# A second C product and the skip sum on GpSimd, with 1 + u and 1 - w of the softplus moved there from ScalarE, and buffers shifted by a few elements

## What was changed

GpSimd makes the C products of states 1 and 11. ScalarE writes xc times the skip weight to tmp (4 instructions a chunk), GpSimd adds that to the product of state 1, and TensorE's skip matmuls and the diagonal matrix go away. w = 1 + u and 1 - w become tensor_scalar instructions of GpSimd at states 8 and 10 of the round. Several buffers start 2 elements (8 bytes) later (`sb_apart`), c_wide 3 later, and a block of hs is 388 instead of 385 elements apart. ScalarE's work for the next chunk is partly issued one scan later in a state.

```diff
-POOL_C = 1
+POOL_C = (1, 11)
-ACT_U, ACT_W, ACT_LN, ACT_V = 6, 7, 8, 9
+ACT_U, ACT_LN = 6, 8
+ACT_SKIP = {14: (0, 1), 15: (2, 3)}
+POOL_W, POOL_V, POOL_DELTA, POOL_DU = 8, 10, 11, 12
+        def sb_apart(name, *dims):
...
+            flat = sb(name, [P, APART + size])[:, APART:]      # APART = 2
-        xc = sb("xc", [P, 2, MC, HALF])
+        xc = sb_apart("xc", 2, MC, HALF)
-        tmp = sb("tmp", [P, MC, HALF])
+        tmp = sb_apart("tmp", MC, HALF)
-        b_wide = sb("b_wide", [P, SLOTS, HALF])
-        c_wide = sb("c_wide", [P, HALF])
+        b_wide = sb_apart("b_wide", SLOTS, HALF)
+        c_wide = sb("c_wide", [P, 3 + HALF])[:, 3:]
-        hs = sb("hs", [P, 2, MC, 1 + HALF])
+        hs = sb("hs", [P, 2, MC, HS_PITCH])[:, :, :, 0:1 + HALF]   # HS_PITCH = 388
-        fwd_in = sb("fwd_in", [P, KC, HALF])
-        res_in = sb("res_in", [P, KC, HALF])
+        fwd_in = sb_apart("fwd_in", KC, HALF)
+        res_in = sb_apart("res_in", KC, HALF)
 GpSimd
+            def add_skip(ch):
+                k = POOL_C[0]
+                pool.wait_ge(skip_made.sem, skip_made.at(ch.g, MC))
+                pool.wait_ge(pool_cmul_done.sem, pool_cmul_done.at(ch.g, 1))
+                nc.gpsimd.tensor_tensor(hc[:, k % 2], hc[:, k % 2], tmp[:, :, :], ALU.add)...
+                    if n == 0 and s == POOL_W:
+                        nc.gpsimd.tensor_scalar(delta[:, half], du[:, half], 1.0, 1.0, ALU.add, ALU.mult)...
+                    if n == 1 and s == POOL_V:
+                        nc.gpsimd.tensor_scalar(delta[:, half], delta[:, half], -1.0, 1.0, ALU.mult, ALU.add)...
-                    if s == POOL_C + 2:
-                        times_c(cur)
+                    if s - 2 in POOL_C:
+                        times_c(cur, s - 2)
+                    if s - 2 == POOL_C[0]:
+                        add_skip(cur)
 ScalarE
-                    nc.scalar.activation(delta[:, half], du[:, half], ACT.Identity, bias=1.0)...
-                    nc.scalar.activation(delta[:, half], delta[:, half], ACT.Identity, bias=1.0, scale=-1.0)...
+                    nc.scalar.mul(tmp[:, m, :], xc[:, half, m, :], skip[:, back, m:m + 1])...
 TensorE
-            def begin_y(ch):      # matmuls of skip_diag with xc
```

More of the change, by code:

```diff
@@ L30 @@
 SLOTS = 4
+APART = 2
+HS_PITCH = 388
 PARTS = (64, 0, 32)
@@ L33 @@
 NLOW = DT0 + DTR
-PE_SKIP, PE_LOW = 1, 2
+PE_LOW = 1
 PE_STEP = {3: (0, 1), 4: (2, 3)}
@@ L40 @@
 PE_C_FIRST = range(2, 10)
+PE_X_FIRST = (1,)
 PE_X = {1: (0,), 7: (1,), 8: (2,), 9: (3,)}
@@ L55 @@
 ACT_HALO = 14
-POOL_C = 1
+ACT_SKIP = {14: (0, 1), 15: (2, 3)}
+POOL_C = (1, 11)
 POOL_SUB, POOL_T1 = (6, 14), (8, 10)
-POOL_DELTA, POOL_DU = 11, 12
+POOL_W, POOL_V, POOL_DELTA, POOL_DU = 8, 10, 11, 12
 POOL_NORM, POOL_FINAL = 13, 15
-POOL_TAPS, POOL_SKIP, POOL_ROWS = 3, 7, 11
+POOL_TAPS, POOL_ROWS = 3, 11
 DVE_GATE, DVE_OUT, DVE_ROWS = 1, {6: 0, 7: 1}, 9
@@ L165, in sb @@
             return ctx.enter_context(nc.sbuf_tensor(name, shape, dt))
+        def sb_apart(name, *dims):
+            size = 1
+            for d in dims:
+                size *= d
+            flat = sb(name, [P, APART + size])[:, APART:]
+            return flat.rearrange("p (a n) -> p a n", a=dims[0]) if len(dims) == 2 else \
+                flat.rearrange("p (a b n) -> p a b n", a=dims[0], b=dims[1])
         def sem(name, per, ahead=4):
@@ L188, in mamba @@
         tap_diag = sb("tap_diag", [P, DCONV - 1, MC, P])
-        skip_diag = sb("skip_diag", [P, MC, P])
         xin = sb("xin", [P, MC, DCONV - 1 + HALF])
         halo = sb("halo", [P, 2, MC, DCONV - 1])
-        xc = sb("xc", [P, 2, MC, HALF])
+        xc = sb_apart("xc", 2, MC, HALF)
         sz = sb("sz", [P, 2, MC, HALF])
@@ L235, in mamba @@
         NW = 11
-        Y, SKIPPED = DS + 1, 1
+        NC = len(POOL_C)
         weights_loaded = sem("weights_loaded", 16 * NW)
@@ L243, in mamba @@
         taps_set = sem("taps_set", DCONV - 1)
-        skip_set = sem("skip_set", 1)
+        skip_made = sem("skip_made", MC)
+        skip_added = sem("skip_added", 1)
         x_made = sem("x_made", MC)
@@ L273, in mamba @@
         dbx_ready = sem("dbx_ready", DS)
[L274 to L278, removed]
+        c_loaded = sem("c_loaded", 16 * NC)
+        c_ready = sem("c_ready", DS - NC)
+        cmul_done = sem("cmul_done", DS - NC)
+        pool_cmul_done = sem("pool_cmul_done", NC)
+        y_added = sem("y_added", DS)
         yg_ready = sem("yg_ready", 1)
@@ L348, in projected, with pool_products @@
             return ap[:, ::-1, ::-1] if ch.back else ap
+        def pool_products(s):
+            return len([k for k in POOL_C if k < s])
         def vector_products(s):
-            return s - 1 if s > POOL_C else s
+            return s - pool_products(s)
         def dbx_buffer(ch, s):
@@ L401, in load_b, with load_c @@
                              ).then_inc(b_loaded[s % SLOTS].sem, 16)
-            def load_c(ch):
-                wait_apart(sp, pool_cmul_done, ch.g, 0, passed)
-                sp.dma_start(c_wide[:, :], b_dram[ch.half, DS + POOL_C].partition_broadcast(P)
+            def load_c(ch, k):
+                wait_apart(sp, pool_cmul_done, ch.g, pool_products(k), passed)
+                sp.dma_start(c_wide[:, :], b_dram[ch.half, DS + k].partition_broadcast(P)
                              ).then_inc(c_loaded.sem, 16)
@@ L442, in round_ @@
                         load_w_out(cur)
-                    if s == 0:
-                        load_c(cur)
+                    for n, k in enumerate(POOL_C):
+                        if s == (k - 3 if n else 0):
+                            load_c(cur, k)
                     if s + SLOTS < DS:
@@ L492, in set_taps @@
                     diagonal(tap_diag[:, tap - 1], taps[:, ch.back, :, tap], MC).then_inc(taps_set.sem, 1)
[L494 to L497, removed]
+            def add_skip(ch):
+                k = POOL_C[0]
+                pool.wait_ge(skip_made.sem, skip_made.at(ch.g, MC))
+                pool.wait_ge(pool_cmul_done.sem, pool_cmul_done.at(ch.g, 1))
+                nc.gpsimd.tensor_tensor(hc[:, k % 2], hc[:, k % 2], tmp[:, :, :], ALU.add).then_inc(skip_added.sem, 1)
             def centre_w_out(ch):
@@ L503, in centre_w_out, with times_c @@
                                         ).then_inc(w_out_centred.sem, 1)
[L505 to L509, removed]
+            def times_c(ch, k):
+                pool.wait_ge(c_loaded.sem, c_loaded.at(ch.g, 16 * pool_products(k + 1)))
+                pool.wait_ge(scan_done.sem, scan_done.at(ch.g, MC * (k + 1)))
+                pool.wait_ge(y_added.sem, y_added.at(ch.g, k - 1))
+                nc.gpsimd.tensor_tensor(hc[:, k % 2], hs[:, k % 2, :, 1:], wide(c_wide[:, :]), ALU.mult
                                         ).then_inc(pool_cmul_done.sem, 1)
@@ L518, in prepare @@
                                                 ).then_inc(split_step.sem, 1)
+                    if n == 0 and s == POOL_W:
+                        wait_apart(pool, u_ready, g, 1, passed)
+                        nc.gpsimd.tensor_scalar(delta[:, half], du[:, half], 1.0, 1.0, ALU.add, ALU.mult
+                                                ).then_inc(w_ready.sem, 1)
+                    if n == 1 and s == POOL_V:
+                        wait_apart(pool, w_ready, g, 1, passed)
+                        wait_apart(pool, ln_ready, g, 1, passed)
+                        nc.gpsimd.tensor_scalar(delta[:, half], delta[:, half], -1.0, 1.0, ALU.mult, ALU.add
+                                                ).then_inc(v_ready.sem, 1)
                     if s == POOL_T1[n]:
@@ L558, in start @@
                 set_taps(c0)
-                set_skip(c0)
                 for s in range(DS):
@@ L580, in round_ @@
                         set_taps(nn)
-                    if nxt.first and s == POOL_SKIP:
-                        set_skip(nxt)
             def end(ch, after):
@@ L598, in widen_c @@
                     pe.wait_ge(split_step.sem, split_step.at(ch.g, 5))
-                if s == POOL_C:
+                if s in POOL_C:
                     return
@@ L605, in add_state @@
             def add_state(ch, s):
-                if s == POOL_C:
-                    pe.wait_ge(pool_cmul_done.sem, pool_cmul_done.at(ch.g, 1))
+                if s == POOL_C[0]:
+                    pe.wait_ge(skip_added.sem, skip_added.at(ch.g, 1))
+                elif s in POOL_C:
+                    pe.wait_ge(pool_cmul_done.sem, pool_cmul_done.at(ch.g, pool_products(s + 1)))
                 else:
                     pe.wait_ge(cmul_done.sem, cmul_done.at(ch.g, vector_products(s + 1)))
+                if s == 0:
+                    pe.wait_ge(yg_ready.sem, yg_ready.at(ch.g, 0))
                 flat = hc[:, s % 2].rearrange("p m n -> p (m n)")
@@ L612, in add_state @@
                     last = nc.tensor.matmul(y_bank[:, c:c + 512], ident[:, :], flat[:, c:c + 512],
```

(80 more changed lines are left out.)

## The program it belongs to

```python
xin, z = jnp.split(x @ ip, 2, axis=-1)
xc = silu(causal_conv4(xin, cw) + cb)                 # DI = 512 channels
dbl = xc @ xp                                         # dt (16), Bm (16), Cm (16)
delta = jax.nn.softplus(dt @ dw + db)
A = -jnp.exp(alog)
# selective scan, DS = 16 states, 768 time steps for each of 8 batch items
h = jnp.exp(d_t[..., None] * A) * h + (d_t * x_t)[..., None] * B_t[:, None, :]
y = jnp.einsum('bds,bs->bd', h, C_t)
out = (ys + xc * Dpar) * silu(z) @ op
```

## Baseline

| | |
|---|---|
| profiled execution | 12257.91 us, span 12256.1 us |
| VectorE busy | 11099.0 us (91%) |
| GpSimd busy | 9688.1 us (79%) |
| ScalarE busy | 8460.2 us (69%) |
| TensorE matmul busy | 11274.9 us (92%), ends modelled |
| from 300 to 11000 us: VectorE, GpSimd, ScalarE busy | 10425.93, 9487.18, 7951.54 of 10700 us |

### Its profile

How to read it: one execution, slowest core, us unless ns; L and a number is a source line. 1 busy time by engine, 2 the same in 40 slices (tenths; PEclk the granted TensorE clock), 3 DMA queues, 4 the chain that set the end, 5 groups by cost and what they waited for, 6 DMA issues and landing times. The chain is left out here.

```text
span 12256.1 us, 147114 instructions
## 1 busy us (share of the span) xinstructions
PE 11274.9 (92%) x31734; PEld 5645.2 (46%) x31734; DVE 11099.0 (91%) x11556; ACT 8460.2 (69%) x16133; POOL 9688.1 (79%) x3157
## 2 busy tenths in 40 slices
PE   7999999999999999989999999999999999976899
PEld 3444444444444444444444444444444444444577
DVE  6999999999999999999999999999999999955333
ACT  6777777777777777777777777777777777731232
POOL 5888989998988999988888899998888999930000
PEclk9999999999999999999999999999999999987999
DMA  2111111111111111111111111111111111110000
GB/s 60 47 46 47 47 55 52 48 52 54 46 48 45 54 53 51 49 51 50 46 46 47 53 52 52 49 56 48 46 47 47 55 53 52 48 33 0 4 8 10
DMA packets 427594, 553.53 MB, mean 45 GB/s; under 512 B 87456, under 2 KB 407888, under 8 KB 426720
## 3 DMA queue, kind: packets, MB, share of 16 engines
q1 hardware_dynamic: 426720, 544.23, 15.0%
HBM read 493.68 MB, written 50.38 MB: 44 GB/s over the span
## 5 line engine op out<-in xcount | busy, mean ns | idle before, releaser
L570 POOL TENSOR_TENSOR dbx<-du,b_wide 128x1536 f32<-128x1536 f32 x2048 | 7038.4, 3449 | 727.7 <-DVE hs L1048 720.3
L1048 DVE TENSOR_TENSOR_SCAN hs<-a_bank,dbx 128x384 f32<-128x384 f32 (+1 forms) x7936 | 6967.5, 936 | 249.1 <-ACT a_bank L930 218.1
L930 ACT ACTIVATE a_bank<-delta,decay 128x384 f32<-128x384 f32 x7936 | 4497.8, 582 | 2262.7 <-DVE hs L1048 2223.9
L612 PE MATMUL y_bank<-hc,ident 128*128 128x512 f32 x12288 | 5650.3, 596 | 0.0
L612 PEld LDWEIGHTS y_bank<-hc,ident 128*128 128x128 f32 x12288 | 2286.2, 190 | 2517.0 <-issue 2278.0
L994 DVE TENSOR_TENSOR hc<-hs,c_bank 128x1536 f32<-128x1536 f32 x1920 | 3315.5, 1727 | 1.1 <-PE c_bank L602 0.8
L632 PE MATMUL prep_bank<-X,w_in 128*128 128x384 f32 x4144 | 1499.7, 495 | 209.9 <-DVE hs L1048 190.0
L668 PE MATMUL prep_bank<-xin,tap_diag 128*128 128x384 f32 x3120 | 1114.0, 493 | 60.5 <-ACT prep_bank L817 53.4
L632 PEld LDWEIGHTS prep_bank<-X,w_in 128*128 128x128 f32 x4144 | 749.1, 190 | 808.9 <-DVE hs L1048 274.6
L602 PE MATMUL c_bank<-bc_parts,pick 112*128 112x384 bf16 x1920 | 634.3, 330 | 396.2 <-DVE hc L994 392.5
L526 POOL TENSOR_TENSOR tmp<-tmp,du 128x1536 f32<-128x1536 f32 x258 | 889.6, 3448 | 8.6 <-ACT du L855 6.9
(11 more groups left out here) (166 smaller groups left out, 9731.7 us busy)
## 6 DMA issues: line engine op xcount, KB each, us to landing
b_wide<-bc_scratch SPq DMA_DIRECT2D x2052, 192.0 KB, 3.0
c_wide<-bc_scratch SPq DMA_DIRECT2D x128, 192.0 KB, 3.6
fwd_scratch<-fo SPq DMA_DIRECT2D x64, 384.0 KB, 2.5
fwd_in<-fwd_scratch SPq DMA_DIRECT2D x64, 384.0 KB, 3.4
res_scratch<-fo SPq DMA_DIRECT2D x32, 384.0 KB, 2.9
res_in<-res_scratch SPq DMA_DIRECT2D x32, 384.0 KB, 3.9
w_in<-in_L_conv_in_proj SPq DMA_DIRECT2D x9, 1024.0 KB, 5.6
bc_scratch<-low SPq DMA_DIRECT2D x129, 48.0 KB, 2.6
```

Of the source, the lines that this page charges most:

```text
L570: nc.gpsimd.tensor_tensor(dbx_buffer(cur, s)[:, :, 1:], du[:, cur.half], wide(b_wide[:, s % SLOTS, :]), ALU.mult).then_inc(dbx_ready.sem, 1)
L612: last = nc.tensor.matmul(y_bank[:, c:c + 512], ident[:, :], flat[:, c:c + 512], start=False, stop=(s == DS - 1), skip_group_check=True)
L930: return nc.scalar.activation(decay_bank(n)[:, 1:1 + HALF], delta[:, ch.half, c, :], ACT.Exp, scale=decay[:, ch.back, c, s:s + 1])
L1048: nc.vector.tensor_tensor_scan(hs[:, s % 2, c, first:], decay_bank(n)[:, first:1 + HALF], dbx_buffer(cur, s)[:, c, first:], 0.0, ALU.mult, ...
```

## Expected

The prediction took VectorE, 97% busy, to bound the rounds; 12258 - 221 (C product) - 20 (ScalarE) + 15 (GpSimd queueing) = 12032 us, between 11940 and 12260.

## Measured

The changed kernel takes 12379.14 us (median of 4 runs, 12369.76 to 12389.01) against 12257.51 us: 121.6 us slower, a ratio of 1.01 with a 95% interval of 1.0084 to 1.0116. I had forecast 12032 us. Medians here are over all runs and ratios over those in the chip's faster state; one run each of two later kernels, 13515.71 and 13024.46 us, fell in its slower one.

The account below looks back on a forecast made before the run.

Parts of the forecast that it names:

- VectorE bounds the rounds, and one product less is worth 221 us: VectorE, 97% busy from 5000 to 6390 us: one C product of 1.73 us a round leaves, 221 us in 128 rounds.
- TensorE loses its skip matmuls, which nothing waits for: TensorE's skip matmuls go away; nothing waits for them, so the forecast sum has no term for it.
- The shifts make GpSimd's two-input operations take 2.75 to 3.1 us: GpSimd's two-input operations, 3.45 us before, were expected at 2.75 to 3.1 us with inputs 8 bytes apart.
- The load that was worked out from it, about 76 us of GpSimd a round: GpSimd, 23 two-input operations at 2.9 us: about 76 us a round, under VectorE's 80.4.
- The one way to a slower kernel that was named: Shifts do nothing for GpSimd's speed; it sets the round at 86.1 us, not 84.8: about 12420 us; chance of slower 0.18.
- Relief of ScalarE, two passes less against four short multiplications more, is worth 20 us: ScalarE loses two mid-round passes of 1.48 us that hold up decays, gets four short multiplications elsewhere: 20 us gained.
- Queueing on GpSimd costs 15 us: Some queueing on GpSimd behind states 8 to 13 was charged as a loss of 15 us.

## Looking back

### Why the prediction was wrong

The main cause is TensorE's clock. The change takes the skip matmuls away at state 1, moves the low projection there from state 2 and defers the sum of state 1 to state 3. That opens a gap of 3.66 to 3.74 us in TensorE's work in each round. The timeline shows 123 sums of state 1 behind such a gap. In 25 of them the six matmuls took 2.74 to 2.79 us, at a granted clock of 1.00 (2.4 GHz) in the two whose clock was read. In the other 98 they took 3.93 to 5.33 us: the clock was 0.59 on average over 4 us in one (4.48 us), and 0.50 (1.2 GHz) throughout in another (5.33 us). VectorE waits for the slow sum and for the decays behind it. Six more matmuls of zeros in that gap, and nothing else, took the kernel from 12379 to 12214 us: the gap shrank to 1.16 us, the clock stayed at 1.00, and VectorE's waits for the sum, 78.7 us, went away. The Trainium skill, TensorE: Matmul & The Clock Gate, section What's actually happening, puts it so: "the default state is throttled, and activity releases the throttle." By that rule, the trace agrees: in the round with 4.48 us the clock was lower after the idle time and 1.00 again within 5 us of the work's return.

Point by point:

- *VectorE bounds the rounds, and one product less is worth 221 us.* It was the bound (97% busy), and its busy time fell by 178.6 us. That is less than the 218.2 us of the products alone, as the rows of its scans add up to 24 us more than before. And the gain is had only if the others keep step: with state 11's product given back to VectorE the changed kernel lost only 41 us, 12420 against 12379.
- *TensorE loses its skip matmuls, which nothing waits for.* This is the step that failed. Nothing waited for them, but they kept TensorE at work between two waits for VectorE. The forecast put this term at nothing, and TensorE's busy share of 92% does not show where its idle time sits. With the skip term alone back on TensorE, and TensorE's order with it, the kernel took 12124.6 us, so its move costs 255 us. Taken in this order, 165 go through the clock (the gap filled with zeros: 12214 us); 31 through the skip sum in GpSimd's queue (left out as well, with the gap still filled: 12183 us); and 58 lie in TensorE's order and ScalarE's products, not told apart, though the traces point to the order.
- *The shifts make GpSimd's two-input operations take 2.75 to 3.1 us.* Right, 2.90. The load that was worked out from it, about 76 us of GpSimd a round, was too high: the forecast's own figures add up to 73.7, and 1166 us in 16.2 rounds, 72, were measured. The one way to a slower kernel that was named, 3.45 us as before and a full GpSimd, about 12420 us, did not come: GpSimd was 84% busy. That the measured 12379 us lies near it is luck. The Trainium skill, GPSIMD Engine Reference, section 4.1 Engine selection, calls GpSimd's one-input work "roughly line-rate"; the trace agrees so far that its passes take 1.47 us, as ScalarE's 1.48 did.
- *Relief of ScalarE, two passes less against four short multiplications more, is worth 20 us.* Wrong sign for the passes; the multiplications were not measured alone. With 1 + u and 1 - w alone back on ScalarE the kernel took 12330.5 us, 49 less. On GpSimd they stand ahead of dbx of states 9 and 11 and make its second product late for state 13.
- *Queueing on GpSimd costs 15 us.* Too small. VectorE's waits for dbx rose from 24.9 to 109.8 us, and those at state 13 for the second product add some 56 us (22.5 named, 34.0 at the same place without a named releaser and gone with them when the passes were back on ScalarE). A mean load of 84% does not show that two operations of 2.9 us stand ahead of the one that VectorE needs next.

With the skip term on TensorE the rest of the change is worth 133 us; the shifts alone, on the kernel before, gave 26.

### What to carry to other kernels

Before matmuls are taken off a TensorE that seems to have no part in the bound, look at its gaps in the timeline and ask how long they get without them, and which engine waits for the first work behind. Price the move of an operation by its place in the other engine's queue, what it stands ahead of, not by that engine's mean load. When every engine becomes less busy and the time grows, compare the granted clock in short stretches around the longest idle pieces first.

### What the runs showed of the hardware that was not expected

- Behind gaps of 3.66 to 3.74 us in TensorE's work the granted clock fell in some rounds and not in others of the same kernel: six matmuls that take 2.74 us at 1.00 took 2.74 to 5.33 us there, slow in 98 of 123 rounds. The gaps shown of 1.16 us (gap filled with zeros) and 1.34 us (kernel before) left the clock at 1.00. The mean over many rounds (0.97 against 0.99) hardly shows it.
- GpSimd's two-input fp32 operations on 128x1536 fell from 3.45 to 2.90 us, 16%, when several buffers, one of two inputs each time, started 8 bytes later in their allocation; the shifts alone, on the kernel before, gave 2.91 too. The product of hs and c_wide took 3.17 us while hs' four blocks lay 385 elements apart, and takes 2.91 with 388 and c_wide 3 elements later. Scans (936 and 937 ns) and matmuls at a clock of 1.00 (2.74 us for six) kept their times. That the addresses of the two inputs clash is argued from this, not shown.
